# Moving two score groups per item from the feed-forward stage into attention

### What is the reference?

```python
h = layernorm(x, gamma1, beta1)
Q, K, V = heads(h @ Wq + bq), heads(h @ Wk + bk), heads(h @ Wv + bv)      # 16 heads of 32
scores = where(causal, einsum('bhqd,bhkd->bhqk', Q, K) / sqrt(32), -inf)
ctx = einsum('bhqk,bhkd->bhqd', softmax(scores), V).reshape(B, T, C)
x1 = x + (ctx @ Wo + bo)
h2 = layernorm(x1, gamma2, beta2)
x2 = x1 + gelu(h2 @ W1 + b1, exact) @ W2 + b2
return x + gate[:, None, None] * (x2 - x)
```

### Which lines change?

Two score groups per item leave the 16 feed-forward tiles: 22 stand there instead of 24, and only one (S0) instead of two (S0, S1) stands in front of tile 0. In attention, the first two steps have no score group, step 2 has one, steps 3 to 6 have two each, and steps 7 to 19 have one each; before, steps 1 and 2 had two each and steps 3 to 18 one each. The hand-over of the maxima of row tile 2 moves from step 5 to step 8, that of row tile 3 from step 20 to step 21, and GpSimd's split for them stands at steps 6 and 20 instead of 4 and 19. The computation is the same.

```diff
-FEED_AT = {0: S(0, 1), 1: S(2, 3), 2: S(4, 5), 3: S(6), 4: [("G", 0)] + S(7), 5: S(8, 9), 6: S(10), 7: S(11, 12), 8: S(13),
-           9: S(14), 10: [("G", 1)] + S(15), 11: S(16), 12: S(17, 18), 13: S(19), 14: S(20, 21), 15: S(22, 23)}
+FEED_AT = {0: S(0), 1: S(1, 2), 2: S(3, 4), 3: S(5), 4: [("G", 0)] + S(6), 5: S(7, 8), 6: S(9), 7: S(10, 11), 8: S(12),
+           9: S(13), 10: [("G", 1)] + S(14), 11: S(15), 12: S(16, 17), 13: S(18), 14: S(19, 20), 15: S(21)}
 FEED_USES = [u for j in sorted(FEED_AT) for u in FEED_AT[j]]
-STEP_USES = {s: S(25 + s) for s in range(3, 19)}
-STEP_USES.update({1: S(24, 25), 2: S(26, 27), 20: [("G", 3)]})
-STEP_USES[5].append(("G", 2))
+STEP_USES = {s: S(24 + s) for s in range(7, 20)}
+STEP_USES.update({2: S(22), 3: S(23, 24), 4: S(25, 26), 5: S(27, 28), 6: S(29, 30), 21: [("G", 3)]})
+STEP_USES[8].append(("G", 2))
...
+GUARD_SPLIT = {6: 2, 20: 3}
...
-                    if s + 1 in GUARD_AT:
-                        split_max(i, GUARD_AT[s + 1])
+                    if s in GUARD_SPLIT:
+                        split_max(i, GUARD_SPLIT[s])
```

### Where does the old version spend its time?

How to read it: one execution, slowest core, us unless ns; L and a number is a source line. 1 busy time by engine, 2 the same in 40 slices (tenths; PEclk the granted TensorE clock), 3 DMA queues, 4 the chain that set the end, 5 groups by cost and what they waited for, 6 DMA issues and landing times.

```text
span 2798.3 us, 50996 instructions
## 1 busy us (share of the span) xinstructions
PE 2669.6 (95%) x19518; PEld 1456.4 (52%) x19518; DVE 1930.7 (69%) x4272; ACT 1414.0 (51%) x2339; POOL 653.2 (23%) x1310
## 2 busy tenths in 40 slices
PE   7858999999999999999999999999999999999989
PEld 5534554555555455555545555554555555455544
DVE  3575867767686776868667685866768686776852
ACT  3284463736546373554637355462735546273641
POOL 1232131322213132221313122131322213132220
PEclk9658999999999999999999999999999999999999
DMA  4212011020201102020110202011020201202000
GB/s 130 82 61 50 20 47 38 24 65 21 65 20 43 42 24 64 21 65 20 38 47 21 64 24 65 20 38 48 18 67 24 65 17 34 55 17 69 17 16 16
DMA packets 141956, 117.64 MB, mean 42 GB/s; under 512 B 19344, under 2 KB 111504, under 8 KB 141200
## 3 DMA queue, kind: packets, MB, share of 16 engines
q1 hardware_dynamic: 136032, 112.77, 15.1%
q10 hardware_dynamic: 5680, 1.60, 0.3%
HBM read 46.69 MB, written 16.78 MB: 23 GB/s over the span
## 4 chain that ended last, share of the span: by engine, by line
PE 85%; DVE 8%; ACT 3%; issue 2%; POOL 1%; ACTq 1%; SPq 0%; DMA 0%; POOLq 0%; DVEq 0%
PE dense L807 22%; PE dense L821 18%; PE score L768 17%; PE trans L719 4%; PE dense L834 4%; PE value L894 3%; PE score L866 3%; PE trans L700 2%; DVE score L1143 2%; DVE pt_lo L1025 2%; PE trans L834 2%; PE score L872 2%; PE trans L807 1%; PE dense L700 1%; PE value L896 1%
## 5 line engine op out<-in xcount | busy, mean ns | idle before, releaser
L585 ACT ACTIVATE probs<-trans,small 128x512 f32<-128x512 f32 (+1 forms) x704 | 518.8, 739 | 354.1 <-PE trans L719 301.5
L821 PE MATMUL dense<-w_hi,g_all 128*128 128x512 f16 x2048 | 648.7, 379 | 2.5 <-DVE out_sb L1175 2.5
L1025 DVE TENSOR_TENSOR pt_lo<-probs,pt_hi 128x512 f16<-128x512 f32 (+1 forms) x704 | 487.3, 695 | 237.3 <-PE value L896 186.9
L473 POOL TENSOR_SCALAR_AFFINE_SELECT probs<-probs 128x128 f32<-128x128 f32 (+2 forms) x704 | 292.9, 418 | 1051.1 <-ACT probs L585 1050.1
L575 ACT ACTIVATE probs<-dense,b,small 128x512 f32<-128x512 f32 x240 | 186.7, 778 | 506.9 <-PE dense L807 506.9
L538 ACT ACTIVATE pt_hi<-probs 128x512 f16<-128x512 f32 (+1 forms) x704 | 408.7, 580 | 19.1 <-POOL probs L473 12.3
L821 PE MATMUL dense<-w_lo,g_all 128*128 128x512 f16 x1024 | 387.8, 379 | 0.0
L807 PE MATMUL dense<-h_hi,w_hi 128*128 128x512 f16 x960 | 364.8, 380 | 1.4 <-DVE h_lo L1012 1.4
L807 PE MATMUL dense<-h_hi,w_lo 128*128 128x512 f16 x960 | 364.7, 380 | 0.0
L807 PE MATMUL dense<-h_lo,w_hi 128*128 128x512 f16 x960 | 364.6, 380 | 0.0
L1143 DVE CUSTOM_DVE_ANT_0 score<-score,mask_wide 128x512 f32<-128x512 f32 (+1 forms) x512 | 317.2, 632 | 60.7 <-PE score L866 58.6
(11 more groups left out here) (192 smaller groups left out, 4424.0 us busy)
## 6 DMA issues: line engine op xcount, KB each, us to landing
stacks<-g_all SPq DMA_DIRECT2D x384, 128.0 KB, 2.4
xn<-in_x SPq DMA_DIRECT2D x64, 256.0 KB, 2.7
out<-out_sb SPq DMA_DIRECT2D x64, 256.0 KB, 2.1
base<-in_x SPq DMA_DIRECT2D x60, 256.0 KB, 2.8
g_all<-in_L_cond_W SPq DMA_DIRECT2D x4, 2048.0 KB, 8.9
stacks<-max_rows SPq DMA_DIRECT2D x128, 4.0 KB, 1.7
base<-in_x ACTq DMA_DIRECT2D x2, 512.0 KB, 5.2
stacks<-in_L_cond_Wq SPq DMA_DIRECT2D x1, 1024.0 KB, 8.3
```

Of the source, the lines that this page charges most:

```text
L473: pool.affine_select(out=own, in_=own, compare_op=ALU.is_ge, fill=0.0, base=0, pattern=[[0, heads], [1, P]], channel_multiplier=-1).then_i ...
L585: act.activation(probs[:, g % 3, 0:width], trans_ps[g % 2][:, 0:width], ACT.Exp, bias=log_p, scale=exp_scale).then_inc(exp_done, 1)
L821: mm = pe.matmul(ff_ps[:], gsrc[:, j, t * P:(t + 1) * P], wsrc[:, j], start=(n == 0), stop=(n == F_MMS - 1))
L1025: dve.tensor_tensor(pt_lo[:, g % 2, 0:width], probs[:, g % 3, 0:width], pt_hi[:, g % 3, 0:width], ALU.subtract).then_inc(p_low, 1)
```

### What were the times without the change?

| what | value |
|---|---|
| median of 3 runs | 2800.11 us (2800.1 to 2801.1) |
| the profiled execution's own time | 2800.03 us |
| its span in the profile | 2798.3 us |
| TensorE (PE) busy | 2669.6 us, 95% |
| VectorE (DVE) busy | 1930.7 us, 69% |
| ScalarE (ACT) busy | 1414.0 us, 51% |
| GpSimd (POOL) busy | 653.2 us, 23% |
| share of the chain that ended last | PE 85%, DVE 8%, ACT 3% |

### Faster or slower?

New time over old: 1.0164, so slower.

The changed kernel takes 2847.31 us (median of 4 runs, 2845.72 to 2848.31) against 2800.61 us for the kernel before on the same chip: a ratio of 1.0164 (95% interval 1.0147 to 1.0182), 46.7 us slower. The profiled execution has a span of 2844.0 us.

What follows compares the result with a forecast made beforehand. TensorE was taken to bound the kernel. Four late VectorE reads, 2.2 us less about 0.4 us absorbed, gave +1.8 us an item, +27 us over fifteen items: 2827 us, range 2804 to 2838 us.

Steps and rivals of the forecast that it cites:

- The wait in front of tile 0 doesn't go: Before tile 0's transpose: TensorE still waits for VectorE's normalised rows, so the transpose comes at most 0.14 us earlier.
- That uses up what the two groups leaving the stage give back, so step 0 starts about when it did: Feed-forward stage: S1's matmuls, about 0.5 us, now cost time behind tile 0, about cancelling the two groups' saving.
- Step 3 is released at the same time, four groups behind: Attention's step 3: VectorE reads S22 only behind the first probabilities, at 1309.12, and release stays at 1309.80.
- VectorE's four late reads: Attention steps 5 to 9: reads of about 0.56 us each leave VectorE's idle time; TensorE's bank waits add 1.8 us an item.
- the price of the wait in step 3: Attention's step 3: TensorE's wait for a score bank read, 0.95 us before; release unchanged, no loss of clock counted.
- TensorE stops only for VectorE: Where the change acts: TensorE's only waits are for VectorE, 0.95 us before tile 0 and 0.95 us in step 3.

### Why the forecast had the direction right and the size too small

I forecast 2827 us (2804 to 2838); the kernel took 2847.31 us. The main cause of the 46.7 us is where VectorE now reads the score groups: about 31 us hang on it, the clock's share included. In attention's first two steps it has none to read and idles (2.25 us instead of 1.15 us ahead of the first probabilities); four reads that were done ahead of step 3 come later, where VectorE has hardly a free moment (busy 9.38 of 9.96 us from step 3 to step 9 before), and TensorE waits for score banks from step 3 to step 9. With the groups and the hand-overs put back into their early steps (S22 to S27 in steps 0 to 2), and the feed-forward stage left as changed, the kernel took 2816.3 us; with the reads of steps 4 to 6 cut to 128 columns it took 2816.67 us. Some 11 us of this is TensorE's clock, which fell at the end of the wait in step 3.

- "The wait in front of tile 0 doesn't go" was right. From S0 to the transpose it is 2.12 us in both traces, since the transpose waits for the normalised rows in any case. The matmuls of S1, the group that left this place, ran inside that wait at no cost. Put back there (in a kernel whose clock was held up by needless matmuls in step 3), they returned 0.47 us an item, and the time went from 2835.35 to 2826.98 us.
- "That uses up what the two groups leaving the stage give back, so step 0 starts about when it did" was right: 0.1 us later in each item.
- "Step 3 is released at the same time, four groups behind" was right: S22 is now the first group that VectorE reads behind the first probabilities, where it was S26, and the stretch from step 0 to step 3 has the same length at full clock.
- That VectorE's four late reads cost 1.8 us an item in steps 5 to 9 named the mechanism and was a little short: at full clock an item loses 2.1 us, of which 1.8 us lie between steps 4 and 9 and 0.1 us each between the transpose and step 0 and between steps 3 and 4. That the 1.8 us fits so well is partly luck. I let VectorE absorb 0.4 us of 2.2 us; from step 3 to step 9 it absorbed next to nothing, but had less to take up: its busy time grew by 1.94 us and the stretch by 2.05 us. Nor is all of it waiting: with the reads cut short TensorE no longer paused between steps 4 and 9, and 0.35 us was left there, about the time of the two more score groups in this stretch. This is 31.5 us for 15 items, where I had 27 us.
- The step that failed is the price of the wait in step 3. I counted that stretch as unchanged, because its end stays where it was, and priced all waits at the full clock. But TensorE, four groups poorer in work, comes to this wait earlier and stands idle 1.27 us instead of 0.95 us. In 7 of 15 items its clock was then granted at 0.50 (1.2 GHz) for 3.4 us, and these items lost 3.7 us instead of 2.1 us, 11.2 us in all. With the wait filled by five needless matmuls the slow stretches vanished and the kernel took 2835.35 us, 12.0 us less and inside my range.
- Item 0, which has no feed-forward work to fill its attention, I took as unchanged; it loses 2.6 us in the traces, and the start of item 1 another 0.9 us. Why is not tested, but the clock has a part in it: one stretch of item 0 at a granted clock of 0.50 lasts 30.7 us (from 190.2 us) where it lasted 27.3 us before (from 189.3 us).
- The hand-over at step 8 I did not price by itself, and I said that TensorE stops only for VectorE, where it also waited 0.2 us an item for GpSimd at the hand-over of step 5. The later hand-overs alone, on the kernel before, cost 0.4 us an item (2806.07 us); in the changed kernel the 0.45 us wait is part of VectorE's delay, as it goes with the shorter reads.

What stays open is why only 7 of 15 items of the traced execution lose the clock, with the same 1.27 us gap in the others. It is not the length of one gap alone: with the groups in steps 0 to 2 TensorE waited 1.29 us in step 1 of every item, and no matmul behind it was slow. Nor does it look like chance: the slow stretches start 167.25 us apart in items 2 to 5 and again in items 13 to 15, and the four of the kernel with shorter reads 658.77 us apart. What sets these distances no run shows.

### What carries over to other kernels?

Work that runs inside a wait can cost nothing, as S1 did here; before taking it out because it shows a wait of its own, look for what the next instruction waits for. When work moves from one place to another, follow the engine that consumes it: the reads here left a time when VectorE idled for one in which it was full, and TensorE, which had the same matmuls, paid. When a change leaves the end of a wait in place but lets TensorE come to it earlier, price the clock behind it too, and see in the granted clock whether it fell.

### What was not expected of the hardware?

TensorE's clock fell to half at the end of a gap of 1.27 us (1.62 us in item 5) between busy stretches, shortly after another of 0.59 us in step 2, in 7 of 15 like places, and the slow stretch lasted 3.4 us. With the later gap filled down to 0.46 us (0.81 us in item 5) it never fell there, and the kernel took 2835.35 instead of 2847.31 us with needless matmuls in it.
